# Three of six copies of the query parts are issued by ScalarE, in its step 14, in place of SyncE

## The diff under test

The Sync engine issues the first three copies (all of part 0) as before. ScalarE issues the other three (parts 1, 1, 2) in step 14 of the same slot, behind its exponential of step 14 and its copy to `pvs`, with waits of its own for the store to `q_dram` and for the free slot of `qx`. All six still count up the same semaphore.

```diff
--- before.py
+++ after.py
@@ -415,7 +415,7 @@
                                  qpart[:, :, :, :].rearrange("p a m q -> p (a m) q")).then_inc(V("q_stored"), 16)
                     wait_alone(sp, (V("q_stored"), s.count(QKV, 16, 16)),
                                (V("scores_ready"), s.count(QKV, STEPS, -3 * STEPS)))
-                    for i, part in enumerate(Q_PART):
+                    for i, part in enumerate(Q_PART[:3]):
                         sp.dma_start(qx[HD * i:HD * (i + 1), r],
                                      q_dram[r, part].rearrange("(h d) q -> d h q", d=HD)).then_inc(q_loaded[r], 16)
                 if s.active(TAIL):
@@ -832,6 +832,14 @@
                         copy(csq[:, :, :].rearrange("p k q -> p (k q)"), tbank[:, :], "csq_ready", ACT.Square)
                     if step == 14 and s.active(SCORES):
                         pv_copy(s, SCORES, 2)
+                    if step == 14 and s.active(QKV):
+
+                        r = s.ring(QKV)
+                        act.wait_ge(V("q_stored"), s.count(QKV, 16, 16))
+                        wait(act, V("scores_ready"), s.count(QKV, STEPS, -3 * STEPS))
+                        for i in range(3, 6):
+                            act.dma_start(qx[HD * i:HD * (i + 1), r],
+                                          q_dram[r, Q_PART[i]].rearrange("(h d) q -> d h q", d=HD)).then_inc(q_loaded[r], 16)
                     if step == 15 and s.active(GATE):
                         act.wait_ge(V("d_drive"), s.count(GATE, 1, 1))
                         wait(act, V("drive_stored"), s.count(GATE, 16, 0))
```

## What the kernel has to compute

```python
x = x + attn(layernorm(x))            # B = 32, S = 256, D = 256, H = 16, HD = 16
x = x + recurrence(layernorm(x), ctx, ctx)
x = x + int8_dense(layernorm(x))

def attn(x):
    q = (x @ wq + bq).reshape(B, S, H, Hd)
    k = x @ wk + bk
    v = x @ wv + bv
    scores = einsum('bqhd,bkd->bhqk', q, k) / sqrt(D)
    out = einsum('bhqk,bkd->bqhd', softmax(scores), v).reshape(B, S, D)
    return out @ wo + bo
```

## Baseline

| | us |
|---|---|
| median of 3 runs | 1358.52 (1358.23 to 1359.02) |
| the profiled execution | 1359.26, span 1357.4 |
| TensorE (PE) busy | 1188.8 (88%) |
| VectorE (DVE) busy | 984.8 (73%) |
| ScalarE (ACT) busy | 617.0 (45%) |
| GpSimd (POOL) busy | 338.7 (25%) |

### One profiled run, no edit

One profiled execution on the slowest core, in us unless ns is written; L12 is line 12 of the kernel. 1 busy time (PEld: TensorE's weight loads), 2 busy tenths in 40 slices (PEclk: granted clock), 3 DMA queues, 4 the chain that ended last, 5 costly groups with the idle time before them and its releaser, 6 DMA issues.

```text
span 1357.4 us, 32897 instructions
## 1 busy us (share of the span) xinstructions
PE 1188.8 (88%) x12281; PEld 865.6 (64%) x12281; DVE 984.8 (73%) x3371; ACT 617.0 (45%) x1481; POOL 338.7 (25%) x491
## 2 busy tenths in 40 slices
PE   3668999999999999999999999987888888888653
PEld 2335666776777666676667766665666766767542
DVE  2756788788778778878877877545888887888543
ACT  1235555655655655565565565642222222222441
POOL 1112233323224233332322422220111111111600
PEclk7888999999999999999999999997999999999897
DMA  6453455355445446545444543101111211111122
GB/s 125 69 91 68 87 98 113 75 105 97 98 96 96 106 87 98 113 76 103 95 100 95 95 101 67 64 32 44 57 54 51 57 52 53 56 50 48 53 102 98
DMA packets 151236, 109.55 MB, mean 81 GB/s; under 512 B 13862, under 2 KB 146982, under 8 KB 151078
## 3 DMA queue, kind: packets, MB, share of 16 engines
q1 hardware_dynamic: 149088, 107.33, 37.0%
q10 hardware_dynamic: 1990, 0.12, 0.1%
HBM read 69.39 MB, written 37.75 MB: 79 GB/s over the span
## 4 chain that ended last, share of the span: by engine, by line
PE 72%; DVE 11%; DMA 8%; ACT 4%; issue 3%; SPq 0%; POOL 0%; ACTq 0%; DVEq 0%; POOLq 0%
PE bank L497 13%; PE bank L681 10%; PE bank L510 9%; PE bank L531 9%; PE bank L629 8%; PE bank L543 8%; DMA out_dram<-xres 5%; PE bank L489 5%; DVE uh L1072 4%; PE bank L596 4%; ACT xres L737 3%; PE bank L518 2%; PE bank L573 2%; DVE ln L1048 2%; DMA pool<-q_parts 1%
## 5 line engine op out<-in xcount | busy, mean ns | idle before, releaser
L955 DVE TENSOR_REDUCE mx<-bank 128x2 f32<-128x512 f32 x512 | 345.5, 681 | 186.9 <-PE bank L543 183.1
L737 ACT ACTIVATE pool<-bank 128x512 f32<-128x512 f32 x512 | 305.6, 599 | 314.1 <-PE bank L531 308.7
L543 PE MATMUL bank<-ka,pool 96*128 96x256 bf16 x1024 | 200.1, 277 | 36.9 <-DMA pool<-q_parts 25.5
L531 PE MATMUL bank<-pool,kb 97*128 97x512 bf16 x512 | 197.0, 387 | 0.3 <-ACT pool L737 0.3
L543 PEld LDWEIGHTS bank<-ka,pool 96*128 96x128 bf16 x1024 | 99.3, 100 | 128.1 <-DMA pool<-q_parts 27.0
L737 ACT ACTIVATE xres<-bank 128x64 f32<-128x64 f32 x256 | 57.1, 223 | 255.3 <-PE bank L681 255.3
L681 PE MATMUL bank<-uh,Apart 128*128 128x32 f16 x3072 | 120.3, 179 | 53.9 <-DVE uh L1072 49.1
L681 PEld LDWEIGHTS bank<-uh,Apart 128*128 128x128 bf16 x3072 | 95.1, 97 | 101.6 <-DVE uh L1072 101.1
L510 PE MATMUL bank<-pool,vst 128*32 128x256 f32 x2048 | 138.8, 388 | 5.2 <-DVE attn L901 1.9
L650 PE MATMUL bank<-WoT,xres 128*128 128x128 f32 x512 | 118.9, 319 | 0.0
L312 POOL TENSOR_TENSOR qres<-qf,qpart 128x512 f32<-128x512 f32 x32 | 37.1, 1159 | 281.7 <-ACT qpart L737 281.7
(11 more groups left out here) (128 smaller groups left out, 2219.4 us busy)
## 6 DMA issues: line engine op xcount, KB each, us to landing
pool<-q_parts SPq DMA_DIRECT2D x192, 128.0 KB, 5.0
q_parts<-qpart SPq DMA_DIRECT2D x32, 384.0 KB, 2.7
xin<-in_x_dram SPq DMA_DIRECT2D x32, 256.0 KB, 3.0
xres<-in_x_dram SPq DMA_DIRECT2D x32, 256.0 KB, 3.1
cin<-in_ctx_dram SPq DMA_DIRECT2D x32, 256.0 KB, 3.7
x_rows<-xres SPq DMA_DIRECT2D x32, 256.0 KB, 2.1
drive_rows<-drive SPq DMA_DIRECT2D x32, 256.0 KB, 2.2
cin<-drive_rows SPq DMA_DIRECT2D x64, 128.0 KB, 3.7
```

The costliest lines, as they stand in the source:

```text
L531: pe.matmul(sbank[step % 2][:, :], kb[0:MROW + 1, r, kt * P:(kt + 1) * P], qx[0:MROW + 1, r, h:h + 2, :], start=True, stop=True).then_inc( ...
L543: ins = pe.matmul(mbank[step % 2][:, e * S:(e + 1) * S], qx[0:MROW, r, h + e, m * P:(m + 1) * P], ka[0:MROW, r, :], start=True, stop=True)
L737: act.activation(dst, src, func, **kw).then_inc(V(signal), 1)
L955: dve.tensor_reduce(mx[:, s.ring(MAXES, 2), H * m + h:H * m + h + 2], mbank[step % 2][:, :].rearrange("p (e q) -> p e q", e=2), AX_X, ALU. ...
```

## Expected

The prediction took TensorE to bound the kernel in the attention stage. About 31 slots with 2.8 us of new wait each add 87 us to 1358.5, giving 1445 us, with a range of 1418 to 1482.

## On the chip

Change in run time: +8.8%.

The changed kernel takes 1478.3 us (median of 4 runs, 1477.95 to 1480.12), the kernel before 1358.4 us in the same comparison: a ratio of 1.0879, 95% interval 1.0865 to 1.0893. That is 119.9 us slower. The profiled execution is the one of 1478.3 us, with a span of 1476.5 us.

The account below looks back on a forecast made before the run.

Parts of the forecast that it names:

- The upper end: Range's top: copies landing at 4.7 us make TensorE wait 3.9 us a slot, giving 1479 us.
- TensorE bounds the slot: Attention stage: TensorE is busy 24.30 of 24.40 us, so a wait put into it lengthens the slot almost one for one.
- Next to nothing of the wait comes back: TensorE's slot: only 0.1 us of idle time could give anything back.
- Before the change the copies have some 3 us of slack or more: Issued by 485.87 us, landing 2.7 to 7.1 us after issue, against TensorE's need at 493.59 us.
- ScalarE issues the three copies behind its copy to `pvs`: ScalarE's step 14: the pvs copy ends at 491.83 us; at 0.45 us an issue, the third is issued about 492.75.
- they land 3.6 us after the third issue: Landing of the three late copies: estimated sooner than the median 4.7 us, so at 496.35 us.
- TensorE waits 2.8 us: Maxima of the next slot's step 0: copies wanted at 493.59 us, landing at 496.35; about 2.8 us of new wait.
- The neighbour that the prediction named: The 256 KB store issued at 491.67 us, beside which the three late copies would land.
- 31 slots with a new wait: Whole kernel: about 31 slots with 2.8 us of new wait each, 87 us in all.
- The clock: TensorE's granted clock: a wait this long might also lower it and add more time; no size given.

## Looking back

### Why the prediction was right, and what its steps missed

The main cause of the longer time is a wait of TensorE, once for each batch: it wants all six copies of the query parts for the first matmuls of the row maxima, and the three that ScalarE now issues in its step 14 land about 3.15 us after that. The prediction forecast this wait, and it is shown. With the same three copies issued by ScalarE in its step 10 the kernel took 1354.3 us, in its step 13 1380.8 us, in step 14 (the change) 1478.3 us; with the Sync engine as issuer at nearly the moment of step 14 it took 1451.8 us. The moment decides, not the engine or its queue. A second cause, for about a third of the loss, is TensorE's clock, which falls behind most of these waits; the prediction left it out of its sum.

The time, 1478.3 us, lies within the predicted range of 1418 to 1482 but near its end; 1445 us was predicted. That it lies inside is in part luck. The upper end stood for copies that land 4.7 us after their issue, which they do (4.75 us in the slot shown), but with 31 slots in place of 27, with an issue reckoned 0.8 us too late and with nothing for the clock; these errors come near to cancelling each other.

- **TensorE bounds the slot (the 16 steps in which the kernel takes on one new batch), and the wait falls on it.** Right. A slot went from 26.13 to 30.57 us. The idle time ahead of the maxima's matmuls that the copies end went from 25.5 to 109.1 us over the kernel.
- **Next to nothing of the wait comes back, as TensorE had 0.1 us of idle time in a slot.** Nearly right: 0.32 us a slot came back, out of two gaps just behind the wait.
- **Before the change the copies have some 3 us of slack or more.** At the median landing of 4.7 us behind the last issue, yes. At the 7.1 us that the prediction names as the longest, a copy issued at 485.87 lands at 492.97, and TensorE wants it at 493.59: 0.6 us. The result does not hang on this step.
- **ScalarE issues the three copies behind its copy to `pvs`, they land 3.6 us after the third issue, and TensorE waits 2.8 us.** Nearly right in the sum, wrong in both terms. ScalarE issues the first two copies 0.34 us ahead of the record of the `pvs` copy that stands before them in the program, so the third is issued 0.5 us behind that copy's start and not 1.3. And it lands 4.75 us after its issue, not 3.6. The errors run against each other, by luck: 0.8 us sooner and 1.15 us later, a wait of 3.15 us, of which 2.83 us remain in the slot's length. What makes the landing longer than estimated was not isolated. The neighbour that the prediction named shows up from the other side: the store of x_rows, issued 0.54 us behind the first two copies, took a median of 4.2 us to land in place of 2.1, and 4.3 us with all copies issued by the Sync engine. The Trainium skill says in "DMA: Bandwidth & Descriptors", section "Issuing engines are not separate DMA queues", that transfers started by different engines interleave on the same 16 DMA engines and that a second issuer saves only issue time; these landings agree.
- **31 slots with a new wait.** Too many. The first four or so were waiting for their copies before the change as well; the number that fits is 27.
- **The clock.** This is the term that the sum left out, mentioned as a possible extra and given no size. In the slot shown TensorE works behind the wait at a granted clock of 0.55 for 3.8 us, which adds 1.61 us. With TensorE kept at work through the wait, the clock stayed at 1.00 and the kernel took 1434.1 us, although it did 640 matmuls more. The Trainium skill describes in "TensorE: Matmul & The Clock Gate", section "Part 1: The HAM clock gate", a gate that lets the clock through at 1.2 or 2.4 GHz by how busy the engine has been; the 0.55 behind an idle stretch and the 1.00 without one agree.

The sum with the measured terms: 27 x 2.83 = 76 us for the wait and 26 x 1.61 = 42 us for the clock (one of these slots kept it) make 118 us of the measured 119.9. The predicted 31 x 2.8 = 87 us was thus 11 us too much for the wait and lacked the 42 us of the clock.

### What to carry to other kernels

Before a transfer is moved to another engine, find the instruction on the bounding engine that waits for it, and count back from there: the landing time under the traffic of that moment, not the best or the median, and then the step at which the new issuer gets to it. Here step 10 was free, step 13 cost 22 us and step 14 cost 120, and which engine issued hardly mattered. Where a wait falls on a TensorE that had none, count its length and, beyond that, what the clock costs behind it.

### What the runs showed of the hardware that was not expected

- The clock's price has a step. With the copies issued in step 13, waits of 0.9 to 1.4 us cost no clock: the granted clock is 1.00 from 170 to 830 us. Waits of about 2.6 us (the late copies on the Sync engine) cost 1.6 us more in some slots and nothing in others: behind idle times of 2.43 us and 2.51 us, one slot apart, the clock was 1.00 and 0.60. In the changed kernel it was 1.00 behind 2.99 us (461.53) and 0.61 behind 3.13 us (490.63). The length of the wait does not settle it: with the late copies on the Sync engine 2.85 us of idle time (ended at 188.13) left the clock at 1.00, and the 2.41 us of the next slot (216.50) were followed by 0.58. What else does was not tested.
- The low clock need not begin with the first matmul behind the wait. In the slot of the changed kernel that begins at 277.62, the matmuls up to 278.82 ran at their usual pace, and the 16 of L510 that follow took 1.91 us in place of 1.07.
- ScalarE's DMA issues are not held back by its own activations: two issues start at 546.16 us, while the exponential ahead of them in the program runs from 546.01 to 546.61 us and the pvs copy, also ahead of them, starts at 546.50 us. In this trace their place in ScalarE's program did not keep the issues behind the end of that work; a transfer that needs its result would need a semaphore to wait on.
- With TensorE kept at work through the wait, the copies landed 0.5 us later in the slot that ends at 563.74 (6.1 us from first issue to use, 557.61 to 563.74, against 5.6 in the changed kernel). In most of its slots the rest of the wait was 0.1 to 0.3 us. No run isolated this.
